# Windowed attention stack: one step per 128-token tile, with the feed-forward of the group before laid into its steps

## What was changed

Every tile becomes one step: scores of tile j, output projection of tile j-1, projections of tile j+2, transposes of q and k of tile j+1, transposed probabilities and context of tile j. The feed-forward of a group is laid into the steps of later turns, one part to a step. Scores are shifted and exponentiated in place in PSUM and divided there before they are transposed. Zeros are gone from keys and values: each head has matmuls of its own over 64 rows, twice as many in all, with 64 moving columns for scores and 32 for the context. The context comes out transposed, so its eight transposes per tile go. The last scaling of q and k moves from VectorE to GpSimd, the clamp of the norms the other way, and the copy of the keys before the tile from GpSimd to ScalarE. The diff, cut to its core:

```diff
 NARROW_BANK = 6
+TURNS = DEPTH * NG
+SPACING = TURNS + 2
 def psum_orders():
-    def halves(what, j, ahead=0):
-        return [(what, 2 * j, ahead), (what, 2 * j + 1, ahead)]
-
     wide, narrow = [], []
-    for j in range(1, GT):
-        n, ahead = (j + 1) % GT, (j + 1) // GT
-        if j > 1:
-            wide += [("q", n, ahead)]
-            narrow += halves("qT", j)
-        wide += [("k", n, ahead), ("ctx", j - 1, 0), ("v", n, ahead), ("s", j, 0)]
-        narrow += halves("pT", j - 1) + halves("kT", j) + halves("cT", j - 1) + [("o", j - 1, 0)]
-    wide += [("q", 1, 1), ("ctx", GT - 1, 0), ("k", 1, 1), ("v", 1, 1), ("s", 0, 1), ("q", 2, 1)]
-    wide += [("ff", 0, 0), ("ff", 1, 0), ("ff", 2, 0), ("y", 0, 0)]
-    narrow += halves("qT", 0, 1) + halves("pT", GT - 1) + halves("kT", 0, 1) + halves("cT", GT - 1)
-    narrow += [("o", GT - 1, 0), ("ln", 0, 0), ("xn", 0, 0)] + halves("qT", 1, 1)
+    for j in range(GT):
+        soon, after = (j + 1) % GT, (j + 1) // GT
+        n, ahead = (j + 2) % GT, (j + 2) // GT
+        wide += [("s", j, 0), ("q", n, ahead), ("k", n, ahead), ("v", n, ahead)]
+        if j == 0:
+            wide += [("y", 0, 0)]
+        if j == GT - 1:
+            wide += [("ff", c, 0) for c in range(3)]
+        wide += [("ctx", j, 0)]
+        narrow += [("o", j, 0), ("qT", 2 * soon, after), ("qT", 2 * soon + 1, after),
+                   ("pT", 2 * j, 0), ("pT", 2 * j + 1, 0), ("kT", 2 * soon, after), ("kT", 2 * soon + 1, after)]
+        if j == 1:
+            narrow += [("ln", 0, 0)]
+        if j == 2:
+            narrow += [("xn", 0, 0)]
     assert len(wide) % WIDE_SLOTS == 0 and len(narrow) % 2 == 0
     return wide, narrow
...
-    def scores(pe, turn, j, first_mask=None):
+    def scores(pe, turn, j, mask):
         wait_room(pe, turn, ("s", j))
         dst = wide_slot(("s", j))
         qkT_sb.wait(pe, turn, 4 * j + 3)
-        k_prev.wait(pe, turn, j)
-        for half in range(2):
-            bank = dst[:, 512 * half:512 * half + 512]
-            mask = first_mask if j == 0 else masks[:, 1, :]
-            pe.matmul(bank, identb[:], mask, start=True, stop=False, skip_group_check=True)
-            for c in range(4):
-                hp = 4 * half + c
-                for w in range(NW):
-                    last = pe.matmul(bank[WIN * w:WIN * (w + 1), c * P:(c + 1) * P],
-                                     qT[:, hp, WIN * w:WIN * (w + 1)],
-                                     kT[j % 2][:, hp, :, WIN * w:WIN * (w + 2)],
+        for h2 in range(2):
+            pe.matmul(dst[:, 512 * h2:512 * h2 + 512], identb[:], mask, start=True, stop=False,
+                      skip_group_check=True)
+        for hp in range(HP):
+            for w in range(NW):
+                for h2 in range(2):
+                    rows = slice(DH * h2, DH * h2 + DH)
+                    last = pe.matmul(dst[WIN * w:WIN * (w + 1), 512 * h2 + DH * hp:512 * h2 + DH * (hp + 1)],
+                                     qT[rows, hp, WIN * w:WIN * (w + 1)],
+                                     kT[j % 2][rows, hp, WIN * w:WIN * (w + 2)],
                                      start=False, stop=True, skip_group_check=True)
         last.then_inc(s_ps.sem, 1)
     def transpose_probabilities(pe, turn, j):
-        exp_sb.wait(pe, turn, j)
+        probs.wait(pe, turn, j)
         for half in range(2):
             use = ("pT", 2 * j + half)
             wait_room(pe, turn, use)
             for c in range(4):
                 hp = 4 * half + c
-                src = pr[j % 2][:, 2 * hp:2 * hp + 2, :].rearrange("p a b -> p (a b)")
+                src = pr[:, 2 * hp:2 * hp + 2, :].rearrange("p a b -> p (a b)")
                 last = pe.transpose(narrow_bank(use)[:, c * P:(c + 1) * P], src, ident[:])
             last.then_inc(pT_ps.sem, 1)
     def attend(pe, turn, j):
+
         wait_room(pe, turn, ("ctx", j))
         dst = wide_slot(("ctx", j))
         v_keys_wait(pe, turn, j)
-        for hp in range(HP):
-            if hp % 4 == 0:
-                pT_sb.wait(pe, turn, 2 * j + hp // 4)
+        pT_sb.wait(pe, turn, 2 * j + 1)
+        settle(pe)
+        for i in range(HP):
             for w in range(NW):
-                last = pe.matmul(dst[WIN * w:WIN * (w + 1), hp * P:(hp + 1) * P],
-                                 pT[:, hp, WIN * w:WIN * (w + 1)],
-                                 vbd[j % 2][:, w, :, hp * DH:(hp + 1) * DH],
-                                 start=True, stop=True)
+                for h2 in range(2):
+                    hp = (i + 4 * h2) % HP
+                    rows = slice(DH * h2, DH * h2 + DH)
+                    last = pe.matmul(dst[rows, P * hp + WIN * w:P * hp + WIN * (w + 1)],
+                                     vbd[j % 2][rows, w, hp * DH:(hp + 1) * DH],
+                                     pT[rows, hp, WIN * w:WIN * (w + 1)],
+                                     start=True, stop=True)
         last.then_inc(ctx_ps.sem, 1)
-    def transpose_context(pe, turn, j):
-        ctx_sb.wait(pe, turn, j)
-        for half in range(2):
-            use = ("cT", 2 * j + half)
-            wait_room(pe, turn, use)
-            for c in range(4):
-                hp = 4 * half + c
-                last = pe.transpose(narrow_bank(use)[:, c * P:(c + 1) * P], cn[:, hp * P:(hp + 1) * P], ident[:])
-            last.then_inc(cT_ps.sem, 1)
-
     def project_out(pe, turn, j):
+
+        if j:
+            cT_sb.wait(pe, turn, 2 * (j - 1) + 1)
+        else:
+            cT_sb.wait(pe, turn, -1)
         wait_room(pe, turn, ("o", j))
         for hp in range(HP):
-            if hp % 4 == 0:
-                cT_sb.wait(pe, turn, 2 * j + hp // 4)
             last = pe.matmul(narrow_bank(("o", j))[:, 0:P], wo[:, hp, :], cT[:, hp, :],
                              start=(hp == 0), stop=(hp == HP - 1))
         last.then_inc(o_ps.sem, 1)
...
+    def transpose_residual(pe, turn):
         xf_sb.wait(pe, turn, 0)
-        wait_room(pe, turn, ("ln", 0))
         for j in range(GT):
             last = pe.transpose(narrow_bank(("ln", 0))[:, j * P:(j + 1) * P], xf[:, j * P:(j + 1) * P], ident[:])
         last.then_inc(ln_ps.sem, 1)
-        project(pe, turn + 1, 2, "q")
+
+    def transpose_normed(pe, turn):
         xn_sb.wait(pe, turn, 0)
-        wait_room(pe, turn, ("xn", 0))
         for j in range(GT):
             last = pe.transpose(narrow_bank(("xn", 0))[:, j * P:(j + 1) * P], xn[:, j, :], ident[:])
         last.then_inc(xn_ps.sem, 1)
-        xnT_sb.wait(pe, turn, 0)
-        pe.wait_ge(w1_ld, loaded * 16)
-        pe.wait_ge(w2_ld, loaded * 48)
-        settle(pe)
+
+    def grow(pe, turn, c):
+        o, m = FCH[c]
+        dst = wide_slot(("ff", c))
+        pe.matmul(dst[0:m, 0:GW], w1[:, FF + o:FF + o + m], xnT[:], start=True, stop=True)
+        pe.matmul(dst[0:m, GW:2 * GW], w1[:, o:o + m], xnT[:], start=True, stop=True) \
+            .then_inc(ff_ps.sem, 1)
+
...
+    def tensor_turn(pe, turn, step, layer, g):
+        done = nth * LOADS + 1
+        for j in range(GT):
+            soon, after = (j + 1) % GT, turn + (j + 1) // GT
+            n, ahead = (j + 2) % GT, turn + (j + 2) // GT
+            mask = masks[:, 1, :] if j else \
+                masks[:, at((g + (NG - 1)) // NG), :].rearrange("p a n -> p (a n)")
+            scores(pe, turn, j, mask)
+            if j == 1:
+                pe.wait_ge(wo_ld, (layer + (done + 1)) * 16)
+                settle(pe)
+            project_out(pe, turn, j)
+            if j == 2:
+                xs_sb.wait(pe, ahead, 0)
+            for u, what in enumerate("qk"):
+                if j == 2:
+                    pe.wait_ge(wq_ld[u], (layer + (g + 1) // NG) * 16 + done * 16)
+                    settle(pe)
+                project(pe, ahead, n, what)
+            transpose_qk(pe, after, soon, 0)
+            if j == 2:
+                pe.wait_ge(wq_ld[2], (layer + (g + 1) // NG) * 16 + done * 16)
+                settle(pe)
+            project(pe, ahead, n, "v")
+            transpose_probabilities(pe, turn, j)
+            transpose_qk(pe, after, soon, 1)
+            if j == 0:
+                pe.wait_ge(w2_ld, (layer_of_y(step) + done) * 48)
+                settle(pe)
+                wait_room(pe, turn, ("y", 0))
+                shrink(pe, turn)
+            elif j == 1:
+                wait_room(pe, turn, ("ln", 0))
+                transpose_residual(pe, turn)
+            elif j == 2:
+                wait_room(pe, turn, ("xn", 0))
+                transpose_normed(pe, turn)
+            else:
+                pe.wait_ge(w1_ld, (layer_of_ff(step) + done) * 16)
+                settle(pe)
+                xnT_sb.wait(pe, turn, 0)
+                for c in range(3):
+                    wait_room(pe, turn, ("ff", c))
+                    grow(pe, turn, c)
+            attend(pe, turn, j)
...
+        s_ps.wait(act, turn, j - 1)
+        for half in range(2):
```

(264 more changed lines are left out.)

498 lines of the change are left out of this document (142 added, 356 removed).

## The computation

```python
def attn_layer(x, Wqkv, qs, ksc, Wo):            # x is 1 x 2048 x 128, 16 heads of 64
    q, k, v = jnp.split(x @ Wqkv, 3, -1)          # 128 -> 3 * 1024, then split into heads
    q, k = l2norm(q) * qs, l2norm(k) * ksc
    q = q * cos * scale + rotate_half(q) * sin * scale
    k = k * cos / scale + rotate_half(k) * sin / scale
    # windows of 32 tokens look at themselves and the window before them
    sim = where(mask, -max, einsum('bhwie,bhwje->bhwij', bq, bk2) * 8.0)
    out = einsum('bhwij,bhwje->bhwie', softmax(sim, -1), bv2)
    return out @ Wo
def ffn_layer(x, g, bln, W1, b1, W2, b2):
    a, gate = jnp.split((layernorm(x) * g + bln) @ W1 + b1, 2, -1)   # 128 -> 2 * 341
    return a * gelu(gate) @ W2 + b2
for i in range(6):
    x = attn_layer(shift_tokens(x), ...) + x      # half of the channels come from the token before
    x = ffn_layer(shift_tokens(x), ...) + x
```

## Where the time went without the edit

| What | Value |
|---|---|
| Time, median of 3 runs | 6535.34 us (6524.8 to 6538.51) |
| Profiled execution, span | 6521.8 us |
| TensorE (PE) busy | 5578.1 us, 86% |
| VectorE (DVE) busy | 5012.8 us, 77% |
| ScalarE (ACT) busy | 3769.5 us, 58% |
| GpSimd (POOL) busy | 3423.8 us, 52% |
| Mean granted TensorE clock | 0.944 of full |

### Its profile

The page is one execution under the profiler, slowest core; times in us unless marked ns, Lnnn a source line. Parts: engine busy times, 40 slices in busy tenths (PEclk is TensorE's granted clock), DMA queues, the critical chain, the costliest instruction groups (busy, mean ns, idle before and its releaser), DMA issues. The chain is left out here.

```text
span 6521.8 us, 142043 instructions
## 1 busy us (share of the span) xinstructions
PE 5578.1 (86%) x49788; PEld 3877.4 (59%) x49788; DVE 5012.8 (77%) x6239; ACT 3769.5 (58%) x6856; POOL 3423.8 (52%) x2170
## 2 busy tenths in 40 slices
PE   3688888888888868998998999986888888888888
PEld 1455555555555546777777777764555555555555
DVE  4677777777777776887887888886778877778777
ACT  2455545554455536777777777763555555555554
POOL 1667667766666752210210211125777777777777
PEclk7899999999999989999999999998999999999999
DMA  1122121212212120000000000001221222121212
GB/s 37 46 51 65 45 60 50 65 50 56 51 49 67 49 52 2 2 3 2 3 3 1 3 3 1 1 18 55 51 68 45 67 51 65 48 68 49 64 51 61
DMA packets 184952, 257.28 MB, mean 39 GB/s; under 512 B 54984, under 2 KB 79940, under 8 KB 182468
## 3 DMA queue, kind: packets, MB, share of 16 engines
q1 hardware_dynamic: 184516, 251.14, 14.9%
HBM read 44.44 MB, written 1.05 MB: 7 GB/s over the span
## 5 line engine op out<-in xcount | busy, mean ns | idle before, releaser
L1116 DVE TENSOR_TENSOR f_prod<-ps,f_tab 128x2048 f32<-128x2048 f32 x394 | 901.4, 2288 | 459.7 <-ACT f_sq L948 448.5
L758 PE MATMUL ps<-f_wqkv,f_xs 128*128 128x512 f32 x2360 | 1186.8, 627 | 61.5 <-issue 38.1
L1284 POOL TENSOR_TENSOR f_stat<-f_stat,minus_half 128x16 f32<-128x16 f32 x394 | 1154.2, 2929 | 32.8
L1275 POOL TENSOR_TENSOR f_qk<-f_prod 128x512 f32<-128x512 f32 x394 | 504.0, 1279 | 764.5 <-DVE f_prod L1116 592.2
L1128 DVE TENSOR_TENSOR f_qk<-f_qk,f_stat 128x1024 f32<-128x1024 f32 x392 | 706.9, 1813 | 190.0 <-POOL f_stat L1284 188.5
L1765 DVE TENSOR_REDUCE b_mx<-ps 128x1 f32<-128x512 f32 x1028 | 685.6, 688 | 200.0 <-PE ps L1494 193.8
L1641 ACT ACTIVATE b_p_hi<-ps 128x512 fp32r<-128x512 f32 x1024 | 614.3, 600 | 285.0 <-PE ps L1502 273.1
L1760 DVE TENSOR_TENSOR b_p_lo<-ps,b_p_hi 128x512 fp32r<-128x512 f32 x1024 | 684.7, 683 | 53.1 <-ACT b_p_hi L1641 50.5
L1844 POOL TENSOR_TENSOR b_both<-b_qkv 128x1024 f32<-128x1024 f32 x36 | 68.2, 1894 | 1243.5 <-ACT b_qkv L1626 1243.5
L1502 PE MATMUL ps<-ident,b_pr 128*128 128x128 f32 x4096 | 639.0, 279 | 86.2 <-DVE b_p_lo L1760 64.8
L948 ACT ACTIVATE f_sq<-ps 128x1024 f32<-128x1024 f32 x394 | 404.0, 1025 | 521.8 <-PE ps L758 521.8
(11 more groups left out here) (195 smaller groups left out, 11252.0 us busy)
## 6 DMA issues: line engine op xcount, KB each, us to landing
f_vbd<-f_vtok SPq DMA_DIRECT2D x1176, 128.0 KB, 2.3
f_vbd<-f_vtok SPq DMA_DIRECT2D x784, 64.0 KB, 2.0
f_wqkv<-in_Wqkv SPq DMA_DIRECT2D x14, 1536.0 KB, 8.1
f_wo<-in_Wo SPq DMA_DIRECT2D x12, 512.0 KB, 4.0
f_tabs<-in_tabs SPq DMA_DIRECT2D x2, 2048.0 KB
f_w<-in_W SPq DMA_DIRECT2D x12, 341.0 KB, 3.0
f_w<-in_W SPq DMA_DIRECT2D x24, 64.0 KB
b_w<-in_b_Wkv SPq DMA_DIRECT2D x18, 64.0 KB, 2.0
```

The lines of the kernel that those rows point to most:

```text
L758: last = pe.matmul(dst[:, 512 * half:512 * half + 512], xs[:, j * P:(j + 1) * P], w, start=True, stop=True)
L1116: v.tensor_tensor(prod[u][:], src.unsqueeze(2).broadcast_to([P, H, 2, DH]), tab[j % 2][:, u].unsqueeze(1).broadcast_to([P, H, 2, DH]), ALU ...
L1284: pool.tensor_tensor(st, st, minus_half[:, 0:H], ALU.pow).then_inc(rinv.sem, 1)
```

## Timing with the edit

The kernel now needs 5.2% more time.

The kernel took 6868.24 us (median of 4 runs, 6865.82 to 6870.7) where the kernel before took 6536.02 us: a ratio of 1.0522, 95% interval 1.0504 to 1.0541. It is slower by 332 us, outside the predicted range and on the other side.

The account below looks back on a forecast made before the run. TensorE was taken to bound the stacks: 19.4 - 1.0 + 2.4 = 20.8 us of work plus 0.5 us of waits, 21.3 instead of 22.7 us per tile. Over 192 tiles that saves 270 us, giving 6265 us, range 5930 to 6600 us.

Parts of the forecast that it names:

- 20.8 us of TensorE's work: TensorE per tile: 19.4 us busy before, less 1.0 for the context's transposes, plus 2.4 for more small matmuls.
- 0.5 us of waits per tile: TensorE's idle time left per tile, some 0.5 us where 3.3 stood, as softmax passes six dependent steps before its transposes.
- the doubled matmuls: Scores and context: twice as many small matmuls add nothing if cost goes by columns, 4.0 us if by instructions; 2.4 taken.
- The waits of the feed-forward run: TensorE waits 2.76 us for normalised tokens and 1.50 us for their scaled transpose; each gets a step with other work.
- The context's transposes: Dropped from TensorE's work in each tile, saving 1.04 us, entered in the sum as 1.0.
- The wait for the normalised tokens: TensorE in the feed-forward run: 2.76 us idle, to be laid into a step with other work.
- The strongest way to the other side: Small matmuls cost the same per instruction: 22.4 us of TensorE and 1.2 us of waits per tile, about 6710 us; slower 0.25.

## Afterwards

### Why the prediction was wrong

**The step that failed.** The prediction added up 20.8 us of TensorE's work and 0.5 us of waits per tile, 21.3 us where 22.7 had been. The jump back of TensorE's loop stood in that sum at nothing, with no reason given. Measured from 1000 to 2000 us, the work came out lower than the sum, 19.4 us a tile, and the idle time was 4.4 us instead of 0.5, so a tile took 23.8 us. Of the 4.4 us, 2.4 are idle time that no other engine ends (the profile calls it "issue"), most of it just behind the jump.

**The main cause is code, not arithmetic.** The change doubles the small matmuls of scores and context to 128 instructions each a tile, so the body of TensorE's loop (one turn of four tiles) grew by 60%: 1266 weight loads and as many matmuls where 786 of each stood, counted in the traces. At every jump back TensorE then stood still while its code was fetched again, for some 8 us in a turn of the first stack and 5 us in one of the second, with VectorE idle behind it. Around the jump at 1440 us, the granted clock was a mean of 0.64 in the gap and for 8 us after it. With TensorE's loops written out, the kernel after fell from 6868 to 6521 us. The kernel before paid less of this: in its second stack nothing was fetched from 4700 to 5700 us, and with its loops written out it fell only from 6523 to 6391 us. The loops' jumps therefore cost 347 us after and 132 before; the difference of 215 us is about two thirds of the 332 us that were lost. That the length of the body does it was shown without touching the work: two turns in one body of the kernel before put a gap into every second turn of the stack that had none. What costs is the standing still at the jump and not the fetch as such: written out, the kernel after still fetched 111 packets from 4700 to 5700 us, where it had fetched 127 with its loops.

The Trainium skill, "Runtime: NRT & Kernel Launch", section "Instruction fetch mechanics", says that TensorE's instruction memory holds 2048 instructions and is refilled in blocks of 16 KiB (256 instructions), and that a taken branch to a target outside the current window of two pages has to wait for a fetch. The traces agree with the size of the blocks and with a wait at the jump: packets of 16 KB, about 12 per turn when the body has 2532 matmuls and loads. They don't agree with so small a window: the second stack of the kernel before jumps back over 1572 matmuls and loads and fetches nothing.

What stays open is why the first stack of the kernel before does fetch at the same 1572 (70 packets in 700 us). With the matmuls of the odd heads left out of the kernel after, a body of about 1510, it was again the first stack alone that fetched. The place of the body relative to the blocks might explain it, and no run moved it.

**What the prediction left out.** It never asked how many instructions the loop body has. It priced the doubled matmuls only by their time on the array, and read 1000 to 2000 us as one state. The trace of the kernel before showed there turns of 85 us and turns of 91 us, and 35 us in which TensorE stood idle and no other engine ended it. The waits of the feed-forward run, which the prediction held for much of the idle time, were 47 of 146 us there, a third.

**The matmuls.** The prediction added 2.4 us a tile for the doubled count. Measured in a step without a gap, it was +1.1: the context went from 1.95 to 3.92 us, and the scores with their masks from 2.66 to 1.82 us (start of the masks to start of what follows). The term was too high; its error hides part of the others'. The context's transposes, 1.0 us a tile, are gone as foretold; no run put them back alone.

**The waits.** The prediction left 0.5 us of waits a tile once the feed-forward was spread. With the loops written out TensorE still waits 135 us from 1000 to 2000 us, 11.9 us a turn or 3.0 us a tile; the kernel before, written out, waits 9.6 us a turn. The wait for the normalised tokens is still 27.7 us in 11 turns, 2.5 us each, where it was 2.75 us: they hold one of two small PSUM banks, and the transposes of q and k queue up behind it. The transposes of k wait 0.9 us in every tile for the bank of the transposed probabilities, and v waits up to 1.5 us for the slot of the scores, which the in-place softmax keeps longer. Laying work between two dependent steps moved most of these waits to the banks; it did not remove them.

**The rest of the loss.** With no jump on either side the redesign costs 130 us (6521 against 6391 us), 2.7 us for each of the 48 turns; the turns themselves are 3.4 us longer in the mean. The measured parts are four times +1.97 us for the context, four times -0.84 us for the scores, four times -1.04 us for the transposes and +2.3 us of waits: +2.7 us. That the context is on the path was shown by leaving out two of its four windows, with the loops written out and both row halves still in use: 6521 fell to 6229 us, 292 us of the 357 that the matmuls freed, though some 30 us of this may come from the shorter code. That leaving out the context's matmuls of half the heads, with the loops kept, freed almost nothing (6868 to 6849 us) was a miss of mine: the matmuls that were left took as long as all, and the granted clock fell.

**The strongest way to the other side** was put as small matmuls at full price with 1.2 us of waits a tile. The side was right and the mechanism was not: price and waits explain about a third, the jumps of the longer loop the rest.

### What to carry to other kernels

Before splitting matmuls into smaller ones, count the instructions of the loop body on that engine, and look at the instruction queue and at idle time behind the jump that no other engine ends ("issue"): a body that is just short enough is a resource, and a split can spend it. A loop that is fetched again can be written out, which made the kernel before 2.1% faster with no other change. When work is laid between dependent steps, follow the buffers too: the wait goes to whoever shares a bank with the slow step.

### What the runs showed of the hardware

- Matmuls of 64 x 32 weights with 64 columns, alternating between both row halves and over four column places, passed at 12 ns each (128 in 1.58 us); 64 x 64 weights with 32 columns in two places at 30 ns (128 in 3.92 us); the same in one row half only at 61 ns (64 in 3.89 us at a granted clock of 1.00) and at 66 ns (64 in 4.23 us at a mean of 0.91).
- Straight code can be held up by its fetch too: with the loops of the kernel after written out, the scores (128 short instructions and their loads in 1.6 us) and what follows them still met 17 gaps of over 0.7 us marked "issue" from 1000 to 2000 us, up to 1.4 us. In 16 of them an instruction packet landed in the gap or in the 0.5 us ahead of it. The kernel before, written out, waited 1.4 us in all for "issue" there.
- The clamp of 16 norms per partition took 0.37 us on GpSimd and took 1.52 us on VectorE after the move. 389 of the 392 clamps in the kernel after end within 0.06 us of the end of a GpSimd addition or scaling: the clamp at 1504.24 ends at 1505.62, GpSimd's addition (1503.23, 2.36 us) at 1505.59. The three others took 0.18 us; two of them ran beside a power and one started with a scaling. The Trainium skill, "SBUF — State Buffer", section "SBUF: two separate sides", says that some VectorE forms and GpSimd lock a shared pair of ports for a whole instruction; the 389 agree. VectorE was not the bound here, so what this cost was not measured by itself.
